# A decoder layer with experts: rows and shared results stored to two sums, and the shared work of the last four tiles moved behind the tile loop

## The edit

VectorE's addition is gone. SyncE stores x2 itself to the first sum, ScalarE copies the shared down product from PSUM to `base`, and SyncE stores that to the second sum, which so needs no zeros. For tiles 28 to 31 the shared expert's products, their activation and the copy are taken out of the loop: their turned rows are kept in `late_t`, the first up product is issued in the step of tile 31's logits (step 35), and the rest behind the loop, around the tile list's product. The other PSUM banks serve for them in turn. SyncE issues these four tiles' stores behind its first four row loads of the expert pass.

```diff
@@ -262,6 +261,8 @@
         entry_wide = c_prob[:, 0:4 * P].rearrange("p (w c n) -> p w c n", w=2, c=2)
+        late_t = prod[:, 0, 0:RING * DIM].rearrange("p (s k n) -> p s k n", s=RING, k=KC)
+        late_base = prod[:, 0, RING * DIM:2 * RING * DIM].rearrange("p (s d) -> p s d", s=RING)
         row_in = k_blk[:, 1].rearrange("p k h m -> p (k h m)")[:, 0:RING * ROW].rearrange("p (s d) -> p s d", d=ROW)
@@ -282,6 +283,8 @@
+        late_banks = ((ps_qk, ps_score[:, 0:512]), (ps_score[:, 512:1024], ps_kv))
@@ -330,6 +334,20 @@
+        LATE = TILES - RING
+        def is_late(t, i):
+            return i is not None and t.n >= LATE
+        def in_loop(t, i, lag):
+            return live(i, lag) and not is_late(t, i)
+        def turned(t, i):
+            return late_t[:, t.ring] if is_late(t, i) else x2_t
@@ -405,16 +420,16 @@
                     sp.dma_start(fill[:, at:at + ZERO_COLS], zeros[:]).then_inc(S["zero_in"], 16)
-                if i is not None and LOOP_END <= i < LOOP_END + 4:
-                    for j in range(2):
-                        at = ((i - LOOP_END) * 2 + j) * SUM_ZERO_COLS
-                        sp.dma_start(sum_fill[:, at:at + SUM_ZERO_COLS], zeros[:, 0:SUM_ZERO_COLS]).then_inc(S["zero_in"], 16)
-                    if i == LOOP_END:
-                        sp.dma_start(sum_dram[0][0:SPARE_ROWS, :], zeros[:, 0:DIM]).then_inc(S["zero_in"], 16)
-                if live(i, 5):
-                    e = t.later(-5)
+                if i == LOOP_END:
+                    for m in range(SUMS):
+                        sp.dma_start(sum_dram[m][0:SPARE_ROWS, :], zeros[:, 0:DIM]).then_inc(S["zero_in"], 16)
+                d, e = t.later(-4), t.later(-5)
+                if live(i, 4):
+                    sp.wait_ge(S["x2_ready"], d.n + 1)
+                    sp.dma_start(sum_dram[0][bass.ds(d.n * P + SPARE_ROWS, P), :], x2[:, d.ring, 0:DIM]).then_inc(rows_stored[d.ring], 16)
+                if in_loop(e, i, 5):
                     sp.wait_ge(S["sh_down_sb"], e.n + 1)
-                    sp.dma_start(sum_dram[0][bass.ds(e.n * P + SPARE_ROWS, P), :], base[:, e.slot]).then_inc(base_stored[e.slot], 16)
+                    sp.dma_start(sum_dram[1][bass.ds(e.n * P + SPARE_ROWS, P), :], base[:, e.slot]).then_inc(base_stored[e.slot], 16)
@@ -440,6 +455,10 @@
                 expert_rows(0, i)
+            for i in range(LATE, TILES):
+                e = Tile(0, i)
+                sp.wait_ge(S["sh_down_sb"], e.n + 1)
+                sp.dma_start(sum_dram[1][bass.ds(e.n * P + SPARE_ROWS, P), :], late_base[:, e.ring]).then_inc(base_stored[e.slot], 16)
             sp.wait_ge(S["tails_in"], 16 * (EXPERTS - FIRST_TAILS))
@@ -581,13 +600,13 @@
-            def shared_up(bank, columns, t):
+            def shared_up(bank, columns, t, turned_rows=x2_t):
...
                             last = mm(bank[0:width, (w * len(columns) + j) * P:(w * len(columns) + j + 1) * P],
-                                      ws13[:, k, w * SHARED + at:w * SHARED + at + width], x2_t[:, k],
+                                      ws13[:, k, w * SHARED + at:w * SHARED + at + width], turned_rows[:, k],
                                       start=(k == 0), stop=(k == KC - 1))
@@ -597,6 +616,24 @@
+            def late_up(n):
+                t = Tile(0, n)
+                if n == LATE:
+                    pe.wait_ge(S["mix2_ready"], TILES)
+                    pe.wait_ge(S["prob_t_sb"], 2 * TILES)
+                elif n == LATE + 1:
+                    pe.wait_ge(S["kv_sb"], TILES)
+                else:
+                    pe.wait_ge(S["sh_hidden"], 2 * (n - 1))
+                wide, narrow = late_banks[t.slot]
+                shared_up(wide, ((0, P), (P, P)), t, late_t[:, t.ring])
+                shared_up(narrow, ((2 * P, SHARED - 2 * P),), t, late_t[:, t.ring])
+            def late_down(n):
+                pe.wait_ge(S["sh_down_sb"], n)
+                shared_down(Tile(0, n))
@@ -605,11 +642,12 @@
                 if live(i, 2):
-                    free(pe, S["sh_hidden"], 2 * b.n - 5)
+                    if not is_late(e, i):
+                        free(pe, S["sh_hidden"], 2 * b.n - 5)
                     transposed(ps_b, x_round, S["xint_ready"], S["xint_t_mm"], b)
...
                     transposed(ps_c, x2[:, d.ring], S["x2_ready"], S["x2_t_mm"], d)
-                if live(i, 5):
+                if in_loop(e, i, 5):
                     shared_down(e)
@@ -618,7 +656,9 @@
                 if live(i, 4):
-                    product(ps_c, EXPERTS, x2_t, wg_t, S["x2_t_sb"], S["logit_mm"], d)
+                    product(ps_c, EXPERTS, turned(d, i), wg_t, S["x2_t_sb"], S["logit_mm"], d)
+                if i == TILES + 3:
+                    late_up(LATE)
                 if live(i, 3):
@@ -633,7 +673,7 @@
                     pe.wait_ge(S["shared_in"], 16 * (1 + len(WS2_PIECES)))
-                if live(i, 4):
+                if in_loop(d, i, 4):
                     if i is None or i <= TILES:
@@ -714,6 +754,8 @@
                     pe.wait_ge(S["ex_h_t_sb"], n)
+                    if i == 1:
+                        pe.wait_ge(S["sh_down_sb"], TILES)
                     free(pe, S["ex_down_sb"], n - 1)
@@ -721,12 +763,15 @@
-            pe.wait_ge(S["sh_hidden"], 2 * TILES)
+            late_up(LATE + 1)
             entries_to_rows()
+            for n in range(LATE, TILES):
+                late_down(n)
+                if n + 2 < TILES:
+                    late_up(n + 2)
             pe.wait_ge(S["pos_ready"], TILES)
...
             pe.wait_ge(S["eid_ready"], 1)
-            pe.wait_ge(S["sh_down_sb"], TILES)
             transpose_rows(0, 0, 0)
@@ -791,24 +836,35 @@
+            def shared_out(dst, n):
+                act.wait_ge(S["sh_down_mm"], n + 1)
+                copy(dst, ps_a[:, 0:DIM]).then_inc(S["sh_down_sb"], 1)
...
             def emit(t, i):
-                a_, b, c, d = (t.later(-k) for k in range(1, 5))
+                a_, b, c, d, e = (t.later(-k) for k in range(1, 6))
                 if live(i, 2):
...
                 if live(i, 4):
-                    free(act, S["sh_up_mm"], 2 * d.n)
-                    out_of(flat(x2_t), ps_c[:, 0:DIM], S["x2_t_mm"], S["x2_t_sb"], d)
+                    if is_late(d, i):
+                        act.wait_ge(S["raw_ready"], TILES - 1)
+                    else:
+                        free(act, S["sh_up_mm"], 2 * d.n)
+                    out_of(turned(d, i)[:].rearrange("p k n -> p (k n)"), ps_c[:, 0:DIM], S["x2_t_mm"], S["x2_t_sb"], d)
                 if live(i, 3):
...
                             .then_inc(S["prob_t_sb"], 1)
-                if live(i, 4):
+                if in_loop(d, i, 4) or i == TILES:
                     activate(exp_set[:], minus_one[:], ACT.Exp)
+                if in_loop(e, i, 5):
+                    free(act, base_stored[e.slot], e.turn * 16)
+                    shared_out(base[:, e.slot], e.n)
                 if live(i, 2):
@@ -842,11 +898,19 @@
                     act.wait_ge(S["rstd2_ready"], c.n + 1)
-                    free(act, S["sh_down_sb"], c.n - 3)
                     free(act, sent[c.ring], c.lap * (16 * TOPK))
+                    free(act, rows_stored[c.ring], c.lap * 16)
                     activate(x2[:, c.ring, 0:DIM], resid2[:], ACT.Identity, bias=shift2[:], scale=rstd2[:]).then_inc(S["x2_ready"], 1)
...
+            for n in range(LATE, TILES):
+                wide, narrow = late_banks[n % 2]
+                shared_silu(wide, sh_gate[:, 0:2 * P], 2 * P, P, 2 * n)
+                shared_silu(narrow, sh_gate[:, 2 * P:], P, SHARED_PARTS[2], 2 * n + 1)
+                if n > LATE:
+                    shared_out(late_base[:, (n - 1) % RING], n - 1)
+            shared_out(late_base[:, (TILES - 1) % RING], TILES - 1)
@@ -1324,22 +1390,16 @@
-            def shared_gate(t):
+            def shared_gate(t, wide=ps_b, narrow=ps_a):
...
                 free(dve, S["sh_down_mm"], t.n)
-                v.tensor_tensor(sh_hidden[:, 0:2].rearrange("p j n -> p (j n)"), sh_gate[:, 0:2 * P], ps_b[:, 2 * P:4 * P],
+                v.tensor_tensor(sh_hidden[:, 0:2].rearrange("p j n -> p (j n)"), sh_gate[:, 0:2 * P], wide[:, 2 * P:4 * P],
                                 ALU.mult).then_inc(S["sh_hidden"], 1)
...
                 dve.wait_ge(S["sh_silu"], 2 * t.n + 2)
-                v.tensor_tensor(sh_hidden[0:rows, 2], sh_gate[0:rows, 2 * P:], ps_a[0:rows, P:2 * P], ALU.mult)\
+                v.tensor_tensor(sh_hidden[0:rows, 2], sh_gate[0:rows, 2 * P:], narrow[0:rows, P:2 * P], ALU.mult)\
                     .then_inc(S["sh_hidden"], 1)
-            def shared_out(t):
-                dve.wait_ge(S["sh_down_mm"], t.n + 1)
-                free(dve, base_stored[t.slot], t.turn * 16)
-                v.tensor_tensor(base[:, t.slot], ps_a[:, 0:DIM], x2[:, t.ring, 0:DIM], ALU.add).then_inc(S["sh_down_sb"], 1)
@@ -1395,14 +1455,10 @@
```

(18 more changed lines are left out.)

## What the kernel has to compute

```python
def _moe_forward(x, Wg, W1, W3, W2, Ws1, Ws3, Ws2):
    ...
    h = jax.nn.silu(jnp.einsum('td,eid->eti', xt, W1)) * jnp.einsum('td,eid->eti', xt, W3)
    expert_out = jnp.einsum('eti,edi->etd', h, W2)
    y = jnp.einsum('etd,te->td', expert_out, combine)
    z = jax.nn.silu(xt @ Ws1.T) * (xt @ Ws3.T) @ Ws2.T
    return (y + z).reshape(B, S, D)
...
x = _layernorm(x + _L0_ffn_ref(...), axis=-1)
```

## Where the time went without the edit

| what | value |
|---|---|
| time, median of 3 runs | 1084.5 us (1082.24 to 1087.4) |
| profiled execution, own time / span | 1084.26 us / 1082.4 us |
| mean granted TensorE clock | 0.945 |
| busy TensorE / VectorE / GpSimd / ScalarE | 84% / 71% / 62% / 49% of the span |
| first store of zeros behind the regions | 639.43 us |
| first product on an expert's rows | 659.92 us |

### One profiled run, no edit

The page is one execution under the profiler, slowest core; times in us unless marked ns, Lnnn a source line. Parts: engine busy times, 40 slices in busy tenths (PEclk is TensorE's granted clock), DMA queues, the critical chain, the costliest instruction groups (busy, mean ns, idle before and its releaser), DMA issues. The chain is left out here.

```text
span 1082.4 us, 25279 instructions
## 1 busy us (share of the span) xinstructions
PE 911.2 (84%) x6554; PEld 698.3 (65%) x6585; DVE 773.6 (71%) x2809; ACT 534.3 (49%) x1313; POOL 671.6 (62%) x794
## 2 busy tenths in 40 slices
PE   3689939999999999999998645999999999999910
PEld 1367727777777777777777544777777777777700
DVE  5579749898999999898989742555565555655554
ACT  0357737777777777777777611222222222222214
POOL 4655727787877777787875431656656565656643
PEclk9899969999999999999999966999999999999965
DMA  3042742212212121212151123666666666566577
GB/s 113 25 167 77 213 115 71 71 59 62 66 56 79 47 76 51 71 56 66 61 215 67 46 96 96 105 107 104 106 104 104 105 103 108 103 105 105 93 213 272
DMA packets 84598, 107.16 MB, mean 99 GB/s; under 512 B 10215, under 2 KB 74314, under 8 KB 84171
## 3 DMA queue, kind: packets, MB, share of 16 engines
q1 hardware_dynamic: 56339, 65.60, 20.2%
q0 software_dynamic: 26880, 36.32, 18.8%
q10 hardware_dynamic: 1296, 4.19, 1.0%
HBM read 52.57 MB, written 53.51 MB: 98 GB/s over the span
## 5 line engine op out<-in xcount | busy, mean ns | idle before, releaser
L1024 POOL DMA_INDIRECT sum_rows<-prod,sum_row x144 | 223.4, 1551 | 168.5 <-DVE sum_row L1461 122.9
L972 POOL TENSOR_TENSOR prod<-qk 128x256 f32<-128x256 f32 (+3 forms) x128 | 192.8, 1538 | 15.5 <-ACT qk L748 15.5
L980 POOL DMA_INDIRECT sorted_rows<-x,pos x128 | 132.3, 1033 | 55.4 <-issue 34.9
L719 PE MATMUL ps_a<-w,c_prob_t 88*128 x576 | 148.3, 379 | 0.7 <-DVE c_prob_t L1453 0.7
L719 PEld LDWEIGHTS ps_a<-w,c_prob_t 88*128 88x128 f32 x576 | 108.6, 189 | 39.8 <-issue 5.2
L748 ACT ACTIVATE k_blk<-ps_kv 128x256 f32<-128x256 f32 x144 | 55.3, 384 | 138.7 <-PE ps_kv L680 138.6
L1149 DVE TENSOR_REDUCE ps_qkv<-prod 128x16 f32<-128x256 f32 (+3 forms) x128 | 98.7, 817 | 11.4 <-POOL prod L972 11.4
L710 PE MATMUL ps_qkv<-w,k_blk 128*128 x288 | 99.8, 469 | 0.0
L710 PE MATMUL ps_score<-w,k_blk 128*128 x288 | 97.7, 462 | 0.0
L774 ACT ACTIVATE k_blk<-ps_kv,k_bias_blk,k_scale_blk 128x128 f32<-128x128 f32 x256 | 95.4, 454 | 0.1
L1470 DVE TENSOR_SCALAR prod<-ps_a,hit_gate 128x256 f32<-128x256 f32 x144 | 69.7, 484 | 33.3 <-PE ps_a L719 31.9
(11 more groups left out here) (227 smaller groups left out, 2170.3 us busy)
## 6 DMA issues: line engine op xcount, KB each, us to landing
k_blk<-sorted_rows SPq DMA_DIRECT2D x144, 133.0 KB, 2.1
w<-in_w SPq DMA_DIRECT2D x3, 2816.0 KB
w<-sum_rows SPq DMA_DIRECT2D x14, 512.0 KB, 6.4
sum_rows<-zeros SPq DMA_DIRECT2D x8, 528.0 KB, 4.6
xt_in<-in_x_t SPq DMA_DIRECT2D x32, 128.0 KB, 2.5
ctx_in<-in_ctx_t SPq DMA_DIRECT2D x32, 128.0 KB
x_in<-in_x SPq DMA_DIRECT2D x32, 128.0 KB, 2.2
sum_rows<-base SPq DMA_DIRECT2D x32, 128.0 KB, 2.6
```

Of the source, the lines that this page charges most:

```text
L719: last = mm(ps_a[:, 0:DIM], hidden_t[0:HALF, (c - 1) % 2, j], w2[:, j, bass.ds(e_before * DIM, DIM)], start=(j == 0), stop=(j == 1))
L972: last = g.tensor_tensor(products(t, r), q[:, 4 * r:4 * r + 4].unsqueeze(2).broadcast_to(shape), k[:, 0:m].unsqueeze(1).broadcast_to(shape ...
L980: g.indirect_dma_start(out=sorted_dram, out_offset=bass.IndirectOffsetOnAxis(ap=pos[:, t.ring, j:j + 1], axis=0), in_=x2[:, t.ring], in_of ...
L1024: g.indirect_dma_start(out=sum_dram[c % SUMS], out_offset=bass.IndirectOffsetOnAxis(ap=sum_row[:, k:k + 1], axis=0), in_=down[:, k], in_of ...
```

## Forecast, written ahead of the run

It took nearly saturated VectorE to bound the tile loop and SyncE's stores and row loads to set the end from `tail`; 7 + 4 + 2 + 1 = 14 us less, 1084.5 to 1070 us, 8 times in 10 between 1062 and 1079.

## On the chip

Run time went down by 0.95%.

The changed kernel takes 1078.21 us (median of ten, 1072.81 to 1079.55) where the kernel before takes 1087.21 us (median of ten, 1082.24 to 1095.13): by the medians 9.0 us less, and a ratio of 0.9905 with a 95% interval of 0.9886 to 0.9925. The time lies in the range of the prediction, 0.8 us inside its upper end; the gain is two thirds of the 14 us that it summed up. The profiled execution of the changed kernel is the fastest of the ten (1072.81 us), so its span falls by 11.4 us, from 1082.4 to 1071.0.

What follows compares the result with a forecast made beforehand.

Steps and rivals of the forecast that it cites:

- the 14 us that it summed up: Whole kernel: 7 for the steps, 4 for `tail`, 2 for steps 32 to 34, 1 for warm TensorE.
- a warm start of TensorE on the experts' rows: Start of the expert pass: late products in the gap let TensorE reach the first rows warm, 1 us more.
- A step shrinks by 0.34 us: Tile loop: VectorE's next instruction starts 0.34 us after the removed addition; 28 steps give 9.5 us, 7 counted.
- the allowance: Tile loop: 7 us counted instead of 9.5, as other engines take over in some steps.
- ScalarE's copy hides in q_t's wait for TensorE: Tile loop: ScalarE's new copy lies just before q_t's, whose 0.42 us wait for TensorE should hide it.
- The slower outcome, 1091 us: Copy delays q_t and scores; half-clock late products outlast row loads by some 10 us; about 1091 us, slower given 0.05.
- The end of the loop is 6 us shorter: Tile 31's ranks wait only for its router: `tail` 4 us earlier; 2 us from missing gates, up products, steps 32 to 34.
- From `tail` on the time moves forward whole: After the loop: SyncE sets the end with 17.19 us for 16 stores, then row loads; all this moves forward whole.
- the late products, 15 to 30 us of them: Behind the loop: late shared products, estimated at 15 to 30 us, lie mostly in TensorE's 16.70 us wait.

## Looking back

### Why the prediction was right, and where it was off

The main cause of the 9 us is the addition taken from VectorE, though it pays only together with the shared work moved behind the loop (below). VectorE sets the pace of the tile loop: the steps between tile 7 and tile 31 went from 17.45 to mostly 17.21 us, 5.6 us in 24 steps, in every trace without the addition (but for the kernel whose scatters were held back, where GpSimd got in the way), and stayed at 17.45 us with the shared work moved alone. With the four steps before these it is 7.0 us, and 6.8 us in a second trace. From the last `row_max` of the loop to the row `tail`, which the stores of zeros wait for, the way is 1.1 us shorter. These two, 8.1 and 7.9 us together, repeat in two traces of the changed kernel. The medians say 9.0 us, and 10.1 in a second comparison (1086.04 to 1075.98); the 1 to 2 us between are in stretches that vary from one execution to the next (the start up to tile 3 and the expert pass; two traces of the changed kernel differ by some 4 us there), and no run assigns them.

The forecast was 1070 us with a range of 1062 to 1079, and 1078.21 us lies 0.8 us inside it: the direction and the main mechanism were right, and the sum of 14 us was 5 us too large, by the end of the loop and a warm start of TensorE on the experts' rows that didn't come. The width of the range covered that.

- *A step shrinks by 0.34 us, 9.5 us in 28 steps, of which 7 count, as other engines take over in some steps.* The mechanism held, and the size came out: 7.0 and 6.8 us in 28 steps. The reason for the allowance was wrong, so that its size is luck. The other engines took nothing over: in ten steps VectorE waited 5.4 us for GpSimd, 3.1 for TensorE and 2.2 for ScalarE, before and after alike. Nearly every step gained 0.24 us, because an operation of VectorE itself got longer: in the same 340 us of the loop its o_round (the rounding of the cross attention's result) takes 344 ns before and 446 ns after, and 0.34 - 0.10 is the 0.24. These are the two groups (count, busy us, mean ns), before and then after:

```profile
L1144 DVE TENSOR_SCALAR o_round<-mix,o_inv 128x256 f32<-128x256 f32 x20 | 6.9, 344 | 0.0
```

```profile
L1210 DVE TENSOR_SCALAR o_round<-mix,o_inv 128x256 f32<-128x256 f32 x20 | 8.9, 446 | 0.0
```

  Single steps of the changed kernel's trace bear it out: where o_round took 0.34 us (twice in the 24 steps), the way to the next `row_max` was 17.10 and 17.12 us, the full 0.34 less than 17.45; where it took 0.56 us it was 17.32; with the usual 0.45 it was 17.21.

- *ScalarE's copy hides in q_t's wait for TensorE.* Right: the copy of 0.37 us ends 0.14 us ahead of q_t in the full steps, and q_t starts 0.04 us behind TensorE's product for it, before and after. The slower outcome, 1091 us, leaned on a copy that delays q_t and on late products at half clock that outlast the row loads; neither came.
- *The end of the loop is 6 us shorter (4 for `tail`, 2 for the missing gates and products).* This step failed: it measured 1.1 us. What was foreseen did happen: there is no down product ahead of the last logits, and the ranks don't wait for the tile's own shared work. But the forecast priced TensorE's remaining products at the durations they had before. With the shared products gone, TensorE ran at about half its clock in these steps (0.52, 0.65, 0.50, 0.50 in four windows of 10 us, where it had 0.86, 1.00, 1.00, 0.85), and the products left lie on the chain: the attention's output product (ps_a) went from 1.13 to 2.07 us and the projection (ps_c) from 1.03 to 1.91. These are their rows in step 32, before:

```profile
592.08 1.13 PE L651 MATMUL ps_a<-wout,attn_t 128*128 128x256 f32 x4 [0.26 <-ACT attn_t L748]
...
593.16 1.03 PE L571 MATMUL ps_c<-wp_t,oint_t 128*128 128x256 f32 x4
```

  and after:

```profile
584.41 2.07 PE L691 MATMUL ps_a<-wout,attn_t 128*128 128x256 f32 x4
...
586.49 1.91 PE L590 MATMUL ps_c<-wp_t,oint_t 128*128 128x256 f32 x4
```

  With products of the same shapes put back at the old places, their results unused, the way to `tail` took 45.4 us instead of 49.0, although TensorE had more to do, and these two products were back at 1.13 and 1.03 us. So 3.6 us of the missing 4.9 went to the clock; what the rest went to isn't shown. The Trainium skill ("TensorE: Matmul & The Clock Gate", section "What's actually happening") has the array at 1.2 GHz when idle and 2.4 GHz when busy; the near doubling of these products agrees. The busy share of a window doesn't tell the level here, though: with the new stores alone TensorE was busy for 8.86 us of a 10 us window at a clock of 0.50, and before the change for 5.83 us of one at 0.85.
- *From `tail` on the time moves forward whole, and the late products, 15 to 30 us of them, lie mostly in the gap.* Right: 17.19 and 17.45 us for the 16 stores of zeros, 22.0 and 21.8 us from `tail` to the first rows, and the late products behind the loop took 17.2 us and ended 5.57 us ahead of the rows.
- *TensorE reaches the rows warm (at its full clock), 1 us.* Wrong: it idled through those 5.57 us, and the first two transpositions took 0.66 us, as before the change. No row stood behind this term.

The two parts of the change are not worth the sum of what each is worth alone. With the two stores, the copy on ScalarE and no zeros, but all shared work left in the loop, the kernel took 1083.66 us beside 1086.04 (ratio 0.9985, 0.9952 to 1.0019): the steps had their 17.21 us, but the last steps up to `tail` took 58.1 and 57.4 us in two traces instead of 50.1, and gave it back. TensorE was at 0.50 of its clock in stretches where it had 1.00 before, with shared products at half speed (3.52 us for a tile's first up products, 2.05 at full clock) ahead of the chain. With the shared work moved alone the kernel took 1082.56 us (0.9962, 0.9928 to 0.9996). The medians of the two gain 2.4 and 3.5 us; with both it is 9 to 10 us: the shared work behind the loop gains 1.1 us at the end of the loop on the kernel before, but 8.4 and 9.1 us on the two traces with the new stores alone, because it takes the shared products that ran slowly there off the chain. Why the clock falls in those steps with a step shorter by 0.24 us, and not before, is open; no run here tells.

### What to carry to other kernels

Price what is taken away from a stage's idle filler as well as from its chain: before products are moved off TensorE in a stage bound by latency, look at the granted clock there, and put down the products that stay at the low clock's duration. An operation off the engine that sets the pace is worth its distance to the next start, here 0.34 us, less what the new overlap with other engines lengthens, here 0.10 us; compare mean durations by operation in a stretch of the loop to find it, and look at its offset to the other engine's instruction in a single step. And try the parts of a change both alone and together: here one looked worth nothing alone, because its gain was lost in a stage that the other part clears.

### What the runs showed of the hardware

An operation on VectorE that was still running late in one of GpSimd's indirect DMAs ended only behind it. After the change, in the timeline:

```profile
512.89 1.06 POOL L1044 DMA_INDIRECT sorted_rows<-x,pos  x1 [0.16 <-issue]
...
513.59 0.45 DVE L1210 TENSOR_SCALAR o_round<-mix,o_inv 128x256 f32<-128x256 f32 x1
```

And before it:

```profile
519.39 1.06 POOL L980 DMA_INDIRECT sorted_rows<-x,pos  x1 [0.17 <-issue]
...
520.43 0.34 DVE L1144 TENSOR_SCALAR o_round<-mix,o_inv 128x256 f32<-128x256 f32 x1
```

Before, o_round started as the first scatter ended; in the shorter step it starts 0.70 us into it and takes 0.45 us. With the scatters held back until it was done it took 0.34 us in every step. Over the loops of all traces the delayed end has one place: where o_round started 0.57 to 0.73 us into the first scatter's row of 1.06 us, it took 0.42 to 0.58 us and ended 0.09 us behind the row, whenever it had started; where it started 0.81 us or later into the row, it took its 0.34 us. In the last steps of the loop it started 0.25 to 0.36 us into a row of 0.96 to 0.98 us four times in two traces of the changed kernel, and there it took 0.34 to 0.35 us and ended inside the row. So the delay reaches to about the row's end, but it doesn't begin with the row. A second place shows the same with GpSimd's arithmetic. x_round is the same line and form as o_round on another tensor:

```profile
521.06 0.73 POOL L1065 TENSOR_TENSOR x_bp<-x,bp_bc 128x256 f32<-128x256 f32 x1
...
521.24 0.69 DVE L1210 TENSOR_SCALAR x_round<-x,x_inv 128x256 f32<-128x256 f32 x1
```

In all traces together x_round took 0.68 to 0.83 us the 250 times that it started inside a TENSOR_TENSOR of GpSimd, and ended 0.15 to 0.16 us behind it; the six times that it didn't, in the first two tiles, it took 0.35 us. The Trainium skill ("SBUF — State Buffer", section "SBUF: two separate sides") says that VectorE in some modes and GpSimd share a pair of ports as an exclusive lock, and that whoever comes second blocks fully. Ends that follow GpSimd's end agree with that; that o_round ran unhindered early in a row shows that an indirect DMA doesn't block for the whole of its row (spans on GpSimd are rough). By these numbers x_round takes some 0.34 us more than it needs in every full step, before the change and after it, as much as the addition cost; no run here tries to win them, so that isn't shown.

The granted clock of the last steps wasn't the same in two executions of one kernel: with the stores alone it was 1.00, 0.50, 0.81, 0.53 in four windows of one and 0.87, 0.64, 0.84, 0.50 of the other, with 58.1 and 57.4 us for the whole. In the two traces of the changed kernel it agreed within 0.01, at 49.0 us in both.
